# Attention with three transpose banks, a shared bank for PV and output, and the mask in front of QK

## The edit

The transposes take banks 4, 5 and 6 in turn, by the number of the half tile, and wait for the exponential three halves back. PV's sum moves from bank 6 to bank 7, beside the two output transposes; PV therefore waits for the norm that reads the rows from bank 7, and at the last pair of a step for the output copy. The transpose to columns is issued as a product that doesn't begin an accumulation group (`start=False`). The mask product is issued directly in front of QK, behind the odd head's transposes, and the output transposes stand between the even head's and the odd head's. ScalarE's loop over query tiles is written out, and its output copy stands behind the exponentials of head 6 in place of head 7.

```diff
--- before.py
+++ after.py
@@ -57,6 +57,7 @@
 
 C_ID, C_TRI, C_IOTA, C_ONE = 0, P, 2 * P, 3 * P
 C_S128 = 4 * P
+TBANKS = 3
 C_FREQ = C_S128 + NHALF
 C_PIDX, C_DUMMY = C_FREQ + 1, C_FREQ + 2
 C_TOK = C_FREQ + 4
@@ -720,7 +721,7 @@
                 for kb in (2 * piece, 2 * piece + 1):
                     for r in range(4):
                         v0 = (c * HPC + 4 * e + r) * VW
-                        last = mm(ps[32 * r:32 * r + 32, 6, 0:P], V[:, b * QT + kb, v0:v0 + 32],
+                        last = mm(ps[32 * r:32 * r + 32, 7, 2 * P:3 * P], V[:, b * QT + kb, v0:v0 + 32],
                                   PT[:, e, r, kb * P:(kb + 1) * P], start=kb == 0, stop=kb == QT - 1,
                                   tile_position=(0, 32 * r), skip_group_check=True)
                 if piece == 3:
@@ -735,7 +736,8 @@
             def to_cols(quad):
 
                 pe.wait_ge(norm_done, quad + 1)
-                pe.transpose(ps[:, 7, P:2 * P], ctxq[:], ident).then_inc(oct_done, 1)
+                mm(ps[:, 7, P:2 * P], ctxq[:], ident, start=False, stop=True, is_transpose=True,
+                   skip_group_check=True).then_inc(oct_done, 1)
 
             def section_start(s):
                 pe.wait_ge(ld_qk[s], 16 * (8 if s < DC else 16))
@@ -767,35 +769,31 @@
 
                         pe.wait_ge(mask_done, 2 * QT if qt else 2 * QT - 2)
                     for half in range(2):
-
+                        g = 16 * i + 2 * j + half
                         if j % 2 == 0:
                             if half == 0:
                                 pe.wait_ge(sub_even, HPC // 2 * i + j // 2 + 1)
                         else:
                             pe.wait_ge(sub_odd, HPC * i + j + half)
-                        if not (first and j == 0):
-                            pe.wait_ge(exp_done, 16 * i + 2 * j + half - 1)
+                        if g >= TBANKS:
+                            pe.wait_ge(exp_done, g + 1 - TBANKS)
                         for t in range(4):
-                            last = pe.transpose(ps[:, 4 + half, t * P:(t + 1) * P],
+                            last = pe.transpose(ps[:, 4 + g % TBANKS, t * P:(t + 1) * P],
                                                 SC[:, j, half * BLK + t * P:half * BLK + (t + 1) * P], ident)
                         last.then_inc(tslot_done, 1)
                     if j % 2 == 0:
-                        if ahead:
-
-                            pe.wait_ge(ttr_done, HPC * i + j + 3)
-                            mask_even(ahead[1])
+                        if not first:
+                            if j == 0:
+                                pe.wait_ge(octcp_done, i)
+                                to_rows(2 * i - 1)
+                            if j == 4:
+                                to_rows(2 * i)
+                            if j == 6:
+                                to_cols(2 * i)
                         continue
-                    if not first:
-                        if j == 1:
-
-                            pe.wait_ge(octcp_done, i)
-                            to_rows(2 * i - 1)
-                        if j == 5:
-                            to_rows(2 * i)
-                        if j == 7:
-                            to_cols(2 * i)
                     if ahead:
-
+                        pe.wait_ge(ttr_done, HPC * i + j + 2)
+                        mask_even(ahead[1])
                         pe.wait_ge(ttr_done, HPC * i + j + 3)
                         qk_pair(*ahead)
 
@@ -803,8 +801,10 @@
                         if j % 4 == 1:
 
                             pe.wait_ge(exp_done, 16 * i + 2 * j - 2)
-                            if not (first and j == 5):
-                                pe.wait_ge(pvev_done, 2 * i - 1 if j == 1 else 2 * i)
+                            if not first:
+                                pe.wait_ge(norm_done, 2 * i + j // 4)
+                        if j == 7 and not first:
+                            pe.wait_ge(octcp_done, i + 1)
                         for piece in (j % 4 - 1, j % 4):
                             if j < 4:
                                 pv(prev_s, 1, piece)
@@ -816,6 +816,7 @@
                 pe.wait_ge(octcp_done, i)
                 to_rows(2 * i - 1)
                 pe.wait_ge(exp_done, 16 * i)
+                pe.wait_ge(norm_done, 2 * i)
                 for piece in range(4):
                     pv(SEC - 1, 1, piece)
                 to_rows(2 * i)
@@ -1125,13 +1126,13 @@
             def out_copy(s, qt):
                 b, c = divmod(s, DC)
                 t0 = b * S + qt * P
-                go(ctxT[:, c, bass.ds(t0, P) if not isinstance(qt, int) else slice(t0, t0 + P)], ps[:, 7, P:2 * P],
+                go(ctxT[:, c, t0:t0 + P], ps[:, 7, P:2 * P],
                    ACT.Copy).then_inc(octcp_done, 1)
 
             def evac(quad):
 
                 act.wait_ge(pv_done, quad)
-                go(pv_sb[:], ps[:, 6, 0:P], ACT.Copy).then_inc(pvev_done, 1)
+                go(pv_sb[:], ps[:, 7, 2 * P:3 * P], ACT.Copy).then_inc(pvev_done, 1)
 
 
             act.sem_inc(octcp_done, 1)
@@ -1144,35 +1145,37 @@
 
             def body(s, qt):
                 i = s * QT + qt
-                peeled = isinstance(qt, int)
-                first = peeled and i == 0
-                if first:
+                if i == 0:
                     for half in range(2):
                         from_max(0, 1, half)
                 for j in range(HPC):
                     e, r = divmod(j, 4)
-                    if r == 0 and not first:
+                    if r == 0 and i > 0:
 
                         evac(2 * i - 1 + e)
                     for half in range(2):
                         act.wait_ge(tslot_done, 16 * i + 2 * j + half + 1)
-                        go(PT[:, e, r, half * BLK:(half + 1) * BLK], ps[:, 4 + half, :], ACT.Exp,
+                        go(PT[:, e, r, half * BLK:(half + 1) * BLK], ps[:, 4 + (16 * i + 2 * j + half) % TBANKS, :], ACT.Exp,
                            scale=-1.0).then_inc(exp_done, 1)
                         if j % 2 and j < HPC - 1:
                             from_max(i, j + 2, half)
-                        elif j % 2 and (not peeled or qt < QT - 1 or s < SEC - 1):
+                        elif j % 2 and i < SEC * QT - 1:
                             from_max(i + 1, 1, half)
-                if not first:
-                    act.wait_ge(oct_done, i + 1)
-                    out_copy(*((s - 1, QT - 1) if peeled and qt == 0 else (s, qt - 1)))
+                    if j == 6 and i > 0:
+                        act.wait_ge(oct_done, i + 1)
+                        out_copy(*divmod(i - 1, QT))
 
             def end():
-                evac(2 * SEC * QT - 1)
-                evac(2 * SEC * QT)
-                act.wait_ge(oct_done, SEC * QT + 1)
-                out_copy(SEC - 1, QT - 1)
-
-            attention(act, body, end)
+                i = SEC * QT
+                evac(2 * i - 1)
+                evac(2 * i)
+                act.wait_ge(oct_done, i + 1)
+                out_copy(*divmod(i - 1, QT))
+
+            for s in range(SEC):
+                for qt in range(QT):
+                    body(s, qt)
+            end()
 
 
             def root(norm, g):
```

## What the kernel has to compute

```
scores  = q @ k^T * 0.25 + bias          # bias: 2 x 16 x 1024 x 1024, fp32, read from HBM
scores  = where(mask, -1e30, scores)     # mask: 2 x 1024 x 1024
context = softmax(scores, axis=-1) @ v
```

## The kernel as it stood

| | |
|---|---|
| median of 3 runs | 1193.36 us (1190.99 to 1193.88) |
| the profiled execution | 1190.65 us, span 1188.8 us |
| TensorE busy (matmul) | 1086.4 us, 91% of the span |
| ScalarE busy | 773.4 us, 65% |
| VectorE busy | 706.9 us, 59% |
| GpSimd busy | 625.1 us, 53% |
| transposes of the scores, L779 | 2048, busy 286.4 us |
| exponentials, L1159 | 512, busy 291.1 us |
| PV, L723 | 4096, busy 138.3 us |
| QK, L712 | 512, busy 94.9 us |

### One profiled run, no edit

The page is one execution under the profiler, slowest core; times in us unless marked ns, Lnnn a source line. Parts: engine busy times, 40 slices in busy tenths (PEclk is TensorE's granted clock), DMA queues, the critical chain, the costliest instruction groups (busy, mean ns, idle before and its releaser), DMA issues.

```text
span 1188.8 us, 27899 instructions
## 1 busy us (share of the span) xinstructions
PE 1086.4 (91%) x10360; PEld 851.7 (72%) x10360; DVE 706.9 (59%) x1371; ACT 773.4 (65%) x1433; POOL 625.1 (53%) x470
## 2 busy tenths in 40 slices
PE   3888999999999999989999899998628999999995
PEld 3546777777776777767777567656528999999995
DVE  6635666666665666656663305346666778787872
ACT  3446888888887888868885232343216878787872
POOL 4837777778899777757773000000023545454533
PEclk9998999999999999999999999999558999999998
DMA  9498787899889897788871000010365787878752
GB/s 272 142 403 293 249 251 251 256 324 325 266 270 295 296 303 249 252 306 247 250 253 42 0 1 1 1 36 1 111 209 180 203 258 204 263 202 254 211 143 27
DMA packets 107234, 240.68 MB, mean 202 GB/s; under 512 B 14848, under 2 KB 55808, under 8 KB 107136
## 3 DMA queue, kind: packets, MB, share of 16 engines
q1 hardware_dynamic: 96032, 222.57, 56.9%
q0 software_dynamic: 11104, 16.71, 6.9%
HBM read 218.20 MB, written 18.94 MB: 199 GB/s over the span
## 4 chain that ended last, share of the span: by engine, by line
PE 81%; DVE 6%; DMA 4%; POOL 3%; ACT 3%; issue 2%; SPq 1%; POOLq 0%; DVEq 0%; ACTq 0%
PE ps L1006 22%; PE ps L779 20%; PE ps L723 10%; PE ps L712 7%; PE ps L878 5%; PE ps L705 4%; PE ps L885 3%; DMA k_parts<-arena_b 2%; POOL arena_b L536 1%; PE ps L854 1%; SPq L343 1%; PE ps L686 1%; PE ps L837 1%; DVE tail L1462 1%; PE ps L998 1%
## 5 line engine op out<-in xcount | busy, mean ns | idle before, releaser
L1420 DVE CUSTOM_DVE_ANT_0 arena_b<-ps,arena_b 128x1024 f32<-128x1024 f32 x256 | 304.1, 1223 | 159.8 <-PE ps L712 141.9
L1159 ACT ACTIVATE arena_pt<-ps 128x512 f32<-128x512 f32 x512 | 291.1, 594 | 98.9 <-PE ps L779 98.9
L779 PE MATMUL ps<-consts,arena_b 128*128 128x128 f32 x2048 | 286.4, 282 | 1.1 <-ACT arena_pt L1159 0.7
L536 POOL TENSOR_TENSOR arena_b<-arena_b,MN 128x1024 f32<-128x1024 f32 x128 | 274.0, 2140 | 13.9 <-DMA arena_b<-in_fside 12.4
L779 PEld LDWEIGHTS ps<-consts,arena_b 128*128 128x128 f32 x2048 | 220.4, 142 | 84.4 <-issue 73.8
L543 POOL TENSOR_SCALAR arena_b<-arena_b,rowmax 128x1024 f32<-128x1024 f32 x128 | 143.3, 1120 | 122.6 <-DVE rowmax L1420 122.2
L1143 ACT ACTIVATE arena_b<-arena_b,rowmax 128x512 f32<-128x512 f32 x256 | 183.5, 717 | 9.4 <-DVE rowmax L1420 9.3
L608 POOL DMA_INDIRECT out_rows<-ysb,ctxT x46 | 90.0, 1957 | 124.2 <-DVE ysb L1709 114.2
L723 PE MATMUL ps<-arena_pt,V 128*32 128x128 f32 x4096 | 138.3, 276 | 0.0
L723 PEld LDWEIGHTS ps<-arena_pt,V 128*32 128x32 f32 x4096 | 104.1, 109 | 45.9 <-issue 45.8
L593 POOL DMA_DIRECT2D out_rows<-arena_qk x1 | 0.8, 794 | 222.3 <-ACT arena_pt L1224 222.3
(11 more groups left out here) (235 smaller groups left out, 1763.0 us busy)
## 6 DMA issues: line engine op xcount, KB each, us to landing
arena_b<-in_fside SPq DMA_DIRECT2D x256, 512.0 KB, 4.7
arena_b<-in_e_w SPq DMA_DIRECT2D x46, 1024.0 KB, 6.4
q_parts<-arena_b SPq DMA_DIRECT2D x8, 512.0 KB, 6.9
k_parts<-arena_b SPq DMA_DIRECT2D x8, 512.0 KB, 8.8
QF<-q_parts SPq DMA_DIRECT2D x8, 512.0 KB, 6.9
QF<-k_parts SPq DMA_DIRECT2D x8, 512.0 KB, 10.4
QF<-q_parts SPq DMA_DIRECT2D x16, 256.0 KB, 5.2
QF<-k_parts SPq DMA_DIRECT2D x16, 256.0 KB, 5.3
```

What stands on the lines that cost most here:

```text
L536: tt(SC[:, j, :], SC[:, j, :], m.rearrange("p a k -> p (a k)"), ALU.add).then_inc(masked, 1)
L779: last = pe.transpose(ps[:, 4 + half, t * P:(t + 1) * P], SC[:, j, half * BLK + t * P:half * BLK + (t + 1) * P], ident)
L1159: go(PT[:, e, r, half * BLK:(half + 1) * BLK], ps[:, 4 + half, :], ACT.Exp, scale=-1.0).then_inc(exp_done, 1)
L1420: v.tensor_tensor_reduce(out=SC[:, j, :], in0=ps[:, 2 * (j % 2):2 * (j % 2) + 2, :].rearrange("p a k -> p (a k)"), in1=SC[:, j, :], scale= ...
```

## Expected

TensorE's own stream, busy all 30.00 us, was taken to bound the kernel; removing a boundary, taken as 0.13 us a pair over 128 pairs, gains 17 us, giving 1177 us, range 1163 to 1190.

## Timing with the edit

Run time went down by 1.2%.

The changed kernel takes 1177.95 us (median of 4 runs, 1177.16 to 1179.57) against 1192.54 us for the kernel before (4 runs, 1190.99 to 1193.88). The ratio is 0.9876, with a 95% interval of 0.9858 to 0.9893: 14.6 us less.

The account below looks back on a forecast made before the run.

Parts of the forecast that it names:

- Time and bounds: Whole kernel: 1177 us, range 1163 to 1190, from a gain of 17 us with bounds of 9 and 31.
- 0.13 us a pair: TensorE's stream: gain taken for the new order, between at least 0.07 and up to 0.24 us, over 128 pairs.
- The 0.24 us: TensorE's stream: most a pair could gain if mask to QK is also cheaper than transposes to QK.
- the 0.07 and 0.18 us: TensorE's boundaries: mask starts 0.07 us beyond the first block's 0.86; QK some 0.18 us beyond the second block's transposes.
- TensorE sets the pace, and nobody it serves is late: Attention: TensorE is busy all 30.00 us of the stretch, so only shortening its own stream counts.
- The boundary from mask to transposes costs 0.07 us or more, and the new order removes it: Between mask and second transpose block: one boundary goes with the new order, at least 0.07 us a pair.
- The mask to QK may be cheaper than transposes to QK: In front of QK: if the mask's passage is cheaper than the transposes', up to 0.24 us a pair goes.
- Without a third bank the second block would stall: Second transpose block, new order: would start near 405.88, but the first exponentials run from 405.72 to 406.81.
- PV's new waits end half a microsecond early, and the written-out ScalarE loop isn't on the path: PV's waits for norm and output copy end half a microsecond or more before PV; ScalarE's unrolled stream costs nothing.
- The forecast's slow case: Shared bank: PV waits 0.3 us three times each step, costing 29 us against 17 gained: 1205 us; slower 0.08.

## Afterwards

### Why the prediction was right in its time and wrong in its reason

**The main cause.** The third transpose bank brought the gain, all of it. With the old order of TensorE's stream (the mask between the two blocks of transposes, the transpose to rows behind the second; a block is the eight transposes of one head, even or odd) and two banks the kernel took 1194.79 us (ratio to the kernel before 1.0008, 0.9994 to 1.0022); with the same order and three banks it took 1177.54 us (0.9869, 0.9847 to 0.9892), as fast as the changed kernel's 1177.95 us. With two banks each half of the odd head's transposes needed the bank of the same half of the even head's, and started 0.11 to 0.12 us after the exponential that emptied it ended.

**Time and bounds: right, by luck.** 1177 us were forecast and 1177.95 measured; the 17 us of gain were 14.6. The sum took 0.13 us a pair, chosen between 0.07 and 0.24, over 128 pairs. It stood for a cost between two kinds of products that wasn't there, and happened to meet the size of the waits that were. The 0.24 us is not worked out from any row, though the 0.07 and 0.18 us that the forecast names add up to about as much.

**"TensorE sets the pace, and nobody it serves is late": half right.** TensorE's stream does set the pace, since its pairs shrank from 4.235 to 4.107 us and the time with them. But ScalarE, which serves TensorE by emptying its banks, was late in nearly every pair (124 of 128). The step read TensorE's 30.00 us busy of 30 as an engine without waits. A transpose is drawn 0.27 us long, while the next follows after 0.11 us, so waits below some 0.16 us vanish under the modelled ends. The Trainium skill's page Perfetto Trace Analysis, section "Identifying the Most-Contended Engine", says that the busy share of matmuls is a poor measure of how close TensorE is to its limit, as its instructions are pipelined. The trace agrees: TensorE was shown busy all 30.00 us of a stretch whose pairs held two waits each.

**"The boundary from mask to transposes costs 0.07 us or more, and the new order removes it": wrong, and the step that failed.** The 0.51 us from the mask's start to the odd block's, in place of 0.43 for two mask products, were not a cost of going from one kind of product to another. With three banks and the mask still between the blocks, the odd block's first transpose came 0.21 us behind the start of the second mask product, which is half of the 0.43 for two, and that kernel took 1177.66 us (0.9871). Moving the mask alone is worth nothing with three banks; with two banks the whole new order costs some 37 us (ratio 1.0316 against 1.0008), because the mask's 0.43 us had stood where the exponential was being waited for.

**"The mask to QK may be cheaper than transposes to QK": wrong.** In the kernel before, QK started 0.20 us after the last transpose's start, 0.09 over the 0.11 from one transpose to the next. In the changed one QK starts 0.31 us after the last mask product's start, 0.10 over its 0.21. The passage to QK's 64-row tiles costs about the same from either. The Trainium skill's page TensorEngine Tiling (Array Packing), section "Key Properties", says that a change of tiling mode drains TensorE; both numbers here agree with that, though no run isolates it. So of the 0.18 us by which the prediction saw QK come later than eight transposes need, half is this passage, which stays, and half lay inside the block: its second half waited for the second exponential.

**The term of 0.13 us a pair: right in size by another sum.** A pair without an output transpose (to rows or to columns) gained 0.06 us and one with it 0.15. The 0.15 is no single boundary. Two waits of TensorE for an exponential became one, and the output transpose, moved between the blocks, now lies in what is left of the waiting. With the transpose to rows alone put back behind the odd block the kernel took 1184.11 us (0.9924, 0.9900 to 0.9948), 6.2 us more, over 64 pairs.

**"Without a third bank the second block would stall": right, with its consequence left unused.** With the changed order on two banks the kernel took 1232.73 us. The prediction gave the third bank only the part of making the new order possible. The ends of the exponentials that it quoted (about 406.27 and 406.81) lie 0.16 and 0.11 us ahead of the first loads of the two halves in the old order too, at 406.43 and 406.92; held against those starts they would have shown the wait. And with three banks the prediction let the odd block's second half start 1.28 us after the even block's start at the earliest (406.3 less 405.02), taking the first exponential as done by then. In the changed kernel that exponential ended 1.29 us after it and the half's first load came at 1.41 us: a wait is left. In a pair without an output transpose it is about 0.10 us, as the kernel with the old order and three banks shows, where such a pair takes 4.00 us against 4.10.

**"PV's new waits end half a microsecond early, and the written-out ScalarE loop isn't on the path": held.** In the changed kernel the norm ends 1.09 us before PV's first load (438.05 to 439.14), and the output copy 1.15 us before it (442.10 to 443.25). The list of waits has 0.7 us of TensorE waiting for the norm ahead of PV, once. With mask and transpose to rows back in their old places the first of these does not hold: there the load comes 0.11 us after the norm's end (438.02 to 438.13). For the loop only the total speaks: with the shared bank and the loop in place but the banks at two and the order old the time is that of the kernel before within 0.22%. The forecast's slow case, that PV would wait 0.3 us three times in each step, didn't come.

**Why 14.6 and not 16.3.** From one even block's start to the next, a pair took 4.235 us before and 4.107 us after, which over 128 pairs would give 16.3 us. From 250 to 370 us GpSimd makes the second batch's mask as well as its tiles. In that stretch the changed kernel's TensorE started 1580 weight loads, against 1568 before (0.8% more), while from 370 to 490 us it was 1581 against 1535 (3.0% more). Two stretches of the changed kernel; the columns are length, busy time (instructions) of PE, PEld, DVE, ACT and POOL, granted clock, DMA share and GB/s:

```profile
250.00:370.00 120.00, 116.73 (x1555) 88.40 (x1580) 73.98 (x145) 99.70 (x194) 107.97 (x72) 1.00 0.87 299
370.00:490.00 120.00, 116.84 (x1553) 88.24 (x1581) 72.86 (x145) 99.48 (x194) 96.37 (x61) 1.00 0.84 286
```

And the chain of waits of the changed kernel from 250 to 370 us, as shares by line:

```profile
by line: POOL arena_b L537 45.8%; POOL arena_b L544 22.3%; issue 11.2%; POOL MN L488 9.5%; POOL MN L564 3.1%; PE ps L781 2.8%; PE ps L713 1.8%; PE ps L724 1.7%; DVE arena_b L1423 1.1%; DVE rowmax L1423 0.8%; PE ps L706 0.3%; DVEq L1415 0.2%
```

GpSimd is busy 107.97 of 120 us there and fills most of the chain. In the kernel before, the chain of this stretch ran mainly through TensorE, with its transposes alone at 41.2%. In the changed kernel QK's weight loads waited 4.8 us for VectorE in it, against 1.0 before. That makes up to 3.8 us that were given back; that GpSimd's work is the cause is not shown, as no run isolates it.

### What to carry to other kernels

When a tuned engine reads 100% busy, look at the distances between its starts, and at the weight loads, against the pure cost of the instruction; a load that comes 0.11 us after the end of the instruction that the program makes it wait for, pair after pair, is a wait, whatever the profile calls it. The distance alone proves nothing: in the kernel before, PV's first load also comes 0.12 us after the norm's end (412.31 to 412.43), and there PV doesn't wait for the norm at all. Before crediting a new order with a gain, try the extra buffer with the old order: here the buffer alone gave everything. With two banks the mask product, which stood between two uses of the same bank, hid most of the wait, and the order that takes it away cost 3% of the time; with three its place made no difference that could be measured.

### What the runs showed of the hardware

TensorE's first load followed the end of the exponential that it needed by 0.11 to 0.12 us (406.32 to 406.43, 406.80 to 406.92, 433.23 to 433.35), and by as much in at least 124 of the 128 pairs of both traces. Transposes of 128 x 128 fp32 blocks in a row started 0.11 us apart, although each is drawn 0.27 us long. The granted clock was 1.00 in the stretch from 430 to 460 us although transposes are some two fifths of TensorE's time there (sixteen starts 0.11 us apart in a pair of 4.1 to 4.3 us). And one of the two mask products of a pair, by the times the first, has no matmul record in 125 of the 128 pairs in any of the kernels with three banks, nor in the new order on two, while its load is there; in the two kernels with the old order on two banks both are recorded. Why stays open.
